# Graph attention over a sparse adjacency on eight cores: another order of the head, other load pieces, a written plan for the codes, other blocks, more adj slots

### What does this kernel compute?

```python
h = jnp.maximum(_layernorm(x, axis=-1), 0.0)            # x: (8192, 64)
Wh, We = h @ W, entity_embs @ W                         # W: (64, 64)
scores = (Wh @ a1)[:, None] + (We @ a2)[None, :]        # (8192, 8192)
e = jnp.where(scores > 0, scores, 0.2 * scores)
e = jnp.where(adj > 0, e, -9e15)                        # adj: (8192, 8192) int32
attention = jax.nn.softmax(e, axis=1)
return x + jax.nn.elu(attention @ entity_embs + h)
```

### What does the change do?

The entities come as four contiguous pieces, and W and a as one small array instead of W and a copy of a for each partition. VectorE's order in the head is another; GpSimd makes three half pieces of the products instead of two whole ones; the least entity score is found by a minimum and not by the maximum of the negated scores. ScalarE does one Exp of a column (`warm`) behind its Sqrt. The codes' step and engine, and the engine of each mask, stand in written lists instead of formulas. There are 11 codes ahead of step 0 instead of 15, the blocks are 8-10-14-16-16 instead of 8-10-12-16-18, there are eight adj slots instead of six, `FIND_AT` is 7 instead of 6, and the first shift is copied behind code 8.

```diff
-BLOCKS = [8, 10, 12, 16, 18]
-ADJ_SLOTS, CODE_SLOTS, W_SLOTS = 6, 28, 8
-POOL_PARTS = [2, 3]
+BLOCKS = [8, 10, 14, 16, 16]
+ADJ_SLOTS, CODE_SLOTS, W_SLOTS = 8, 28, 8
+HP = JP // 2
+POOL_PRODS = [2 * JP, 2 * JP + HP, 3 * JP + HP]
-MASKS_BY, FIND_AT, LEVELS_AT, CHAIN_AT, SPREAD_AT, ROWS_AT = 8, 6, 7, 4, 5, 3
+FIND_AT, LEVELS_AT, CHAIN_AT, SPREAD_AT, ROWS_AT = 7, 7, 4, 5, 3
-EARLY = 15
+CHAIN_AFTER = 8
-CODE_STEP = [-1 if c < EARLY else max(0, c - CODE_SLOTS + 1,
-                                      min(int((c - LAG) / ARRIVAL), FIRST[BLOCK_OF[c]] - MASKS_BY)) for c in range(NJ)]
+CODE_STEP = [-1, -1, -1, -1, -1, -1, -1, -1, -1, -1, -1, 0, 0, 0, 0, 0, 0, 0, 2, 2, 5, 6, 6, 6, 7, 9, 9, 9, 9, 9,
+             9, 10, 10, 14, 14, 14, 15, 15, 16, 16, 18, 19, 19, 19, 19, 20, 24, 24, 25, 26, 26, 27, 27, 29, 29,
+             31, 31, 32, 34, 35, 36, 36, 37, 39]
+CODES_BY = ("AADAADDA" "ADAAADAAAA" "AADDDDADADAAAA" "AADADDDAADAAAAAA" "ADDDADDADAAAADDA")
+MASKS_ON = ("DDPPDPPD" "PPPPPPPPPP" "PPPPPPPPPPPPDP" "PPPPPPPPPPPPPPPP" "DPPPPPPPPDPPPPDP")
+CODE_ON_ACT = [by == "A" for by in CODES_BY]
+MASK_ON_POOL = [on == "P" for on in MASKS_ON]
...
-    ent_in = nc.dram_tensor("ent", [P, NJ, F], F32, kind="ExternalInput").ap()
-    wT_in = nc.dram_tensor("wT", [F, F], F32, kind="ExternalInput").ap()
-    a_in = nc.dram_tensor("a_wide", [F, 2, P], F32, kind="ExternalInput").ap()
+    ent_in = nc.dram_tensor("ent", [PARTS, P, JP, F], F32, kind="ExternalInput").ap()
+    params_in = nc.dram_tensor("params", [F, F + 2], F32, kind="ExternalInput").ap()
...
-            for k in POOL_PARTS:
-                part = slice(k * JP, (k + 1) * JP)
-                pool.wait_ge(ent_here[k], 16)
+            for first in POOL_PRODS:
+                part = slice(first, first + HP)
+                pool.wait_ge(ent_here[first // JP], 16)
...
             act.wait_ge(var_ready, 1)
             nc.scalar.activation(std[:, :], var[:, :], ACT.Sqrt).then_inc(std_ready, 1)
+            act.wait_ge(std_ready, 1)
+            nc.scalar.activation(warm[:, :], std[:, 0:1], ACT.Exp, scale=-1.0)
...
-            copy_shifts(0)
+                if c == CHAIN_AFTER:
+                    copy_shifts(0)
...
             dve.tensor_copy(wa[:, :, :], wa_ps).then_inc(wa_copied, 1)
+            dve.wait_ge(wa_copied, 1)
+            n_prod = multiply(0, JP)
             dve.wait_ge(squared, 1)
             n = done(dve.tensor_reduce(sq_sum[:, :], work[:, :, :], AX.X, ALU.add))
...
-            n_prod = multiply(0)
+            n_prod = multiply(JP, JP)
...
-            n_prod = multiply(1)
+            n_prod = multiply(3 * JP, HP)
...
-                if c == FIRST[1] - 1:
+                if c == 0:
                     climb(1)
                     average()
-                if c == min(FIRST[1], EARLY - 1):
+                if c == CHAIN_AFTER:
                     for k in range(3):
                         shift_chain(0, k)
...
-            pe.transpose(tops_ps, extremes[:, :], ident[:, :]).then_inc(tops_turned, 1)
-            pe.wait_ge(tops_ready, 1)
-            pe.matmul(ext_ps, ones[0:3, :], tops_diag[:, :], start=True, stop=True).then_inc(ext_spread, 1)
+            for k in range(3):
+                last = pe.matmul(tops_ps[:, k, :], extremes[:, k:k + 1], ident[:, :], start=True, stop=True)
+            last.then_inc(tops_turned, 1)
+            pe.wait_ge(tops_ready, 2)
+            pe.matmul(ext_ps, ones[0:1, :], tops[:, :], start=True, stop=True).then_inc(ext_spread, 1)
```

More of the change, by code:

```diff
@@ L24 @@
 JP = NJ // PARTS
-BLOCKS = [8, 10, 12, 16, 18]
-ADJ_SLOTS, CODE_SLOTS, W_SLOTS = 6, 28, 8
-POOL_PARTS = [2, 3]
+BLOCKS = [8, 10, 14, 16, 16]
+ADJ_SLOTS, CODE_SLOTS, W_SLOTS = 8, 28, 8
+HP = JP // 2
+POOL_PRODS = [2 * JP, 2 * JP + HP, 3 * JP + HP]
 ENT_SUMS = [4, 6]
-MASKS_BY, FIND_AT, LEVELS_AT, CHAIN_AT, SPREAD_AT, ROWS_AT = 8, 6, 7, 4, 5, 3
+FIND_AT, LEVELS_AT, CHAIN_AT, SPREAD_AT, ROWS_AT = 7, 7, 4, 5, 3
 CHAIN = 3
 COPY_AT, TURN_AT, MERGE_AT, SCALE_AT = 2, 2, 5, 9
-EARLY = 15
+CHAIN_AFTER = 8
 SHIFT_DOWN_PE, SHIFT_DOWN_ACT = 2.0 ** -63, 2.0 ** -64
-ARRIVAL, LAG = 1.3, 14.0
 FIRST = [sum(BLOCKS[:b]) for b in range(len(BLOCKS) + 1)]
@@ L50 @@
 assert FIRST[-1] == NJ and all(n % 2 == 0 for n in BLOCKS)
-CODE_STEP = [-1 if c < EARLY else max(0, c - CODE_SLOTS + 1,
-                                      min(int((c - LAG) / ARRIVAL), FIRST[BLOCK_OF[c]] - MASKS_BY)) for c in range(NJ)]
-assert all(c - s < CODE_SLOTS for c, s in enumerate(CODE_STEP))
-COUNT_STEP = [max(CODE_STEP[c], FIRST[BLOCK_OF[c] - 1] - ROWS_AT + 1 if BLOCK_OF[c] > 1 else -1) for c in range(NJ)]
[L59 to L88, removed]
+CODE_STEP = [-1, -1, -1, -1, -1, -1, -1, -1, -1, -1, -1, 0, 0, 0, 0, 0, 0, 0, 2, 2, 5, 6, 6, 6, 7, 9, 9, 9, 9, 9,
[5 more added lines that the diff above has]
+MASK_ON_POOL = [on == "P" for on in MASKS_ON]
+assert len(CODE_STEP) == len(CODE_ON_ACT) == len(MASK_ON_POOL) == NJ
+assert all(0 <= s and c - s < CODE_SLOTS for c, s in enumerate(CODE_STEP) if s >= 0)
+COUNT_STEP = [max(CODE_STEP[c], FIRST[BLOCK_OF[c] - 1] - ROWS_AT + 1 if BLOCK_OF[c] > 1 else -1) for c in range(NJ)]
 def codes_at(step):
@@ L137, in build_program @@
         s2 = sb("s2", [P, NJ])
-        s2_neg = sb("s2_neg", [P, NJ])
         v_cols = sb("v_cols", [P, NJ])
@@ L174, in build_program @@
         parity = sb("parity", [P, 2], BF16)
-        wT = sb("wT_sb", [F, F])
-        a_wide = sb("a_sb", [F, 2, P])
+        params = sb("params_sb", [F, F + 2])
+        warm = sb("warm", [P, 1])
         wa = sb("wa", [P, 2, F])
         extremes = sb("extremes", [P, 3])
-        tops = sb("tops", [3, 1])
-        tops_diag = sb("tops_diag", [3, 3])
+        tops = sb("tops", [1, 3])
         ext = sb("ext", [P, 3])
-        s_min = sb("s_min", [P, 1])
+        s_min = ext[:, 2:3]
+        s_min_neg = sb("s_min_neg", [P, 1])
         bin_width = sb("bin_width", [P, 1])
@@ L211, in build_program @@
         wa_ps = dens[1][:, 0:2 * F].rearrange("p (k f) -> p k f", k=2)
-        tops_ps, ext_ps = dens[1][0:3, P:2 * P], dens[1][:, 2 * P:2 * P + 3]
+        tops_ps, ext_ps = dens[1][0:1, 0:3 * P].rearrange("o (k p) -> o k p", k=3), dens[1][:, 3 * P:3 * P + 3]
         ent_sum_ps = acc[1][:, :]
@@ L270, in _ @@
                 part = slice(k * JP, (k + 1) * JP)
-                sp.dma_start(ent[:, part, :], ent_in[:, part, :]).then_inc(ent_here[k], 16)
+                sp.dma_start(ent[:, part, :], ent_in[k]).then_inc(ent_here[k], 16)
             for c in range(NJ):
@@ L300, in _ @@
             pool.wait_ge(wa_copied, 1)
-            for k in POOL_PARTS:
-                part = slice(k * JP, (k + 1) * JP)
-                pool.wait_ge(ent_here[k], 16)
-                pool.tensor_tensor(ent_prod[:, part, :], ent[:, part, :], wa[:, 1:2, :].to_broadcast([P, JP, F]),
+            for first in POOL_PRODS:
+                part = slice(first, first + HP)
+                pool.wait_ge(ent_here[first // JP], 16)
+                pool.tensor_tensor(ent_prod[:, part, :], ent[:, part, :], wa[:, 1:2, :].to_broadcast([P, HP, F]),
                                    ALU.mult).then_inc(pool_prods, 1)
@@ L339, in _ @@
         def _(act):
-            act.dma_start(wT[:, :], wT_in[:, :]).then_inc(params_here, 16)
-            act.dma_start(a_wide[:, :, :], a_in[:, :, :]).then_inc(params_here, 16)
+            act.dma_start(params[:, :], params_in[:, :]).then_inc(params_here, 16)
             act.wait_ge(ident_ready, 1)
@@ L431, in by_half, with multiply @@
                 return cols.rearrange("p (h q) -> p h q", h=HALVES)
-            def multiply(k):
-                part = slice(k * JP, (k + 1) * JP)
-                dve.wait_ge(ent_here[k], 16)
+            def multiply(first, n):
+                part = slice(first, first + n)
+                dve.wait_ge(ent_here[first // JP], 16)
                 return done(dve.tensor_tensor(ent_prod[:, part, :], ent[:, part, :],
-                                              wa[:, 1:2, :].to_broadcast([P, JP, F]), ALU.mult))
+                                              wa[:, 1:2, :].to_broadcast([P, n, F]), ALU.mult))
             def add_up(k):
                 part = slice(k * JP, (k + 1) * JP)
-                if k in POOL_PARTS:
-                    dve.wait_ge(pool_prods, POOL_PARTS.index(k) + 1)
                 return done(dve.tensor_reduce(s2[:, part], ent_prod[:, part, :], AX.X, ALU.add))
@@ L451, in _ @@
             dve.tensor_copy(wa[:, :, :], wa_ps).then_inc(wa_copied, 1)
+            dve.wait_ge(wa_copied, 1)
+            n_prod = multiply(0, JP)
             dve.wait_ge(squared, 1)
             n = done(dve.tensor_reduce(sq_sum[:, :], work[:, :, :], AX.X, ALU.add))
-            dve.wait_ge(wa_copied, 1)
+            after(n_prod)
+            add_up(0)
+            after(n)
+            dve.tensor_scalar(var[:, :], sq_sum[:, :], 1.0 / F, EPS, ALU.mult, ALU.add).then_inc(var_ready, 1)
             dve.wait_ge(centred, 1)
-            after(n)
```

(49 more changed lines are left out.)

### What does the profiler show before the change?

How to read it: one execution, slowest core, us unless ns; L and a number is a source line. 1 busy time by engine, 2 the same in 40 slices (tenths; PEclk the granted TensorE clock), 3 DMA queues, 4 the chain that set the end, 5 groups by cost and what they waited for, 6 DMA issues and landing times.

```text
span 181.9 us, 3089 instructions; the slowest of 8 cores (175.1 to 181.9 us)
## 1 busy us (share of the span) xinstructions
PE 139.5 (77%) x851; PEld 44.6 (25%) x851; DVE 149.5 (82%) x198; ACT 120.9 (66%) x131; POOL 101.9 (56%) x84
## 2 busy tenths in 40 slices
PE   0099176544999929898678799579898999999960
PEld 0056032201323204222132224114223213122220
DVE  0389966899999489959999976999898999998355
ACT  3104561209999727994879996699798976798411
POOL 2039800499229950249952609971970798999000
PEclk9999969755799996999999999999999999999995
DMA  5899999999999996389897899798000000000001
GB/s 138 200 277 345 331 345 337 351 356 297 317 271 249 298 328 260 120 247 303 290 301 254 318 282 302 240 250 325 15 0 4 2 0 0 0 4 0 2 0 58
DMA packets 10400, 36.45 MB, mean 200 GB/s; under 512 B 1232, under 2 KB 1552, under 8 KB 10384
## 3 DMA queue, kind: packets, MB, share of 16 engines
q1 hardware_dynamic: 10224, 36.18, 62.4%
q10 hardware_dynamic: 160, 0.08, 0.2%
HBM read 36.00 MB, written 0.26 MB: 199 GB/s over the span
## 4 chain that ended last, share of the span: by engine, by line
PE 34%; DVE 20%; issue 17%; ACT 11%; DMA 11%; POOL 3%; DVEq 1%; ACTq 1%; POOLq 0%; SPq 0%
PE acc L792 17%; PE dens L805 9%; DVE weights L589 9%; DMA adj_slots<-adj 7%; ACT weights L383 5%; DMA a_sb<-a_wide 4%; ACT codes L353 3%; DVE codes L531 3%; PE spread L763 3%; POOL codes L319 3%; PE acc L721 2%; DVE ladder L509 1%; DVE s L443 1%; PE acc L819 1%; ACT shift_rows L370 1%
## 5 line engine op out<-in xcount | busy, mean ns | idle before, releaser
L319 POOL TENSOR_TENSOR codes<-codes,shift_rows 128x512 int32<-128x512 int32 x60 | 84.1, 1435 | 36.8 <-ACT shift_rows L370 36.8
L383 ACT ACTIVATE weights<-weights,bias_cols 128x1024 f32<-128x1024 f32 x64 | 72.4, 1143 | 20.6 <-DVE weights L589 19.8
L589 DVE SCALAR_TENSOR_TENSOR weights<-u_rows,v_cols,codes 128x1024 f32<-128x1024 f32 x64 | 79.5, 1273 | 1.7 <-DVE codes L576 0.7
L792 PE MATMUL acc<-weights,ent_sb 128*64 128x512 f32 x256 | 67.2, 623 | 9.6 <-ACT weights L383 9.4
L353 ACT ACTIVATE codes<-adj_slots 128x1024 bf16<-128x1024 int32 x36 | 37.1, 1046 | 8.0 <-DMA adj_slots<-adj 8.0
L531 DVE TENSOR_SCALAR codes<-adj_slots 128x1024 bf16<-128x1024 int32 x28 | 28.1, 1008 | 9.9 <-DMA adj_slots<-adj 9.7
L805 PE MATMUL dens<-weights,ones 128*32 128x512 f32 x256 | 34.1, 605 | 0.0
L792 PEld LDWEIGHTS acc<-weights,ent_sb 128*64 128x64 f32 x256 | 16.1, 139 | 43.2 <-issue 42.2
L763 PE MATMUL spread<-codes,ladder 128*64 128x512 bf16 x128 | 22.8, 434 | 3.6 <-DVE codes L531 3.6
L325 POOL TENSOR_TENSOR sums<-sums,ratio 128x512 f32<-128x512 f32 x4 | 4.2, 1042 | 18.2 <-DVE sums L629 11.5
L304 POOL TENSOR_TENSOR weights<-ent_sb,wa 128x1024 f32<-128x1024 f32 x2 | 6.2, 3140 | 9.9 <-DMA ent_sb<-ent 9.9
(11 more groups left out here) (100 smaller groups left out, 85.2 us busy)
## 6 DMA issues: line engine op xcount, KB each, us to landing
adj_slots<-adj SPq DMA_DIRECT2D x64, 512.0 KB, 7.5
ent_sb<-ent SPq DMA_DIRECT2D x4, 512.0 KB, 9.2
xs<-x SPq DMA_DIRECT2D x1, 256.0 KB, 3.4
out<-result SPq DMA_DIRECT2D x2, 128.0 KB, 1.8
a_sb<-a_wide ACTq DMA_DIRECT2D x1, 64.0 KB, 6.9
wT_sb<-wT ACTq DMA_DIRECT2D x1, 16.0 KB, 3.8
```

What stands on the lines that cost most here:

```text
L319: pool.tensor_tensor(slot, slot, shift_rows[:, b % 2, :].bitcast(I32), ALU.add).then_inc(masked_pool, 1)
L383: nc.scalar.activation(w, w, ACT.Exp, bias=bias_cols[:, s:s + 1]).then_inc(weights_ready, 1)
L589: dve.scalar_tensor_tensor(out=weights[:, s % W_SLOTS, :], in0=u_rows[:, :], scalar=v_cols[:, s:s + 1], in1=codes[:, s % CODE_SLOTS, :], o ...
L792: last = pe.matmul(acc[b % 2][h * F:(h + 1) * F, :], ent[:, s, :], weights[:, s % W_SLOTS, h * BANK:(h + 1) * BANK], start=(s == FIRST[b]) ...
```

### What were the times without the change?

| | before |
|---|---|
| time, median of 3 runs | 184.5 us (184.2 to 185.16) |
| the profiled execution | 183.5 us |
| its span, slowest core (6) | 181.9 us (other cores from 175.1) |
| busy: TensorE, VectorE, ScalarE, GpSimd | 139.5, 149.5, 120.9, 101.9 us |
| mean rate of the loads over the span | 200 GB/s |

### Did it help?

Run time went down by 3.7%.

| | before | after |
|---|---|---|
| time, median of 4 runs | 184.35 us (183.84 to 185.16) | 177.69 us (177.06 to 178.21) |
| ratio | | 0.963, 95% interval 0.958 to 0.968 |
| span of the slowest core | 181.9 us | 176.4 us |

The account below looks back on a forecast made before the run. Bounds by stretch: late first exponent, loads to about 63 us, six slots, TensorE from about 130 us. Gains of 2, 5, about 1 and 0 to 2 us sum to 8 to 10 off 184.5: 175 us, range 168 to 182.

Parts of the forecast that it names:

- the middle gain: Between step 11 and step 27: eight slots and an earlier plan remove most waits for adj, giving 5 us.
- Loads as the limit up to 63 us: From the start to about 63 us loads are the limit; full DMA engines deliver the early steps' codes no earlier.
- the early start: At the head: table load and four early codes leave the path, so the first weight comes 3 to 5 us sooner.
- Steps 11 to 27: From 69.36 to 106.87 us, 16 steps go from 2.34 to 2.0 us each, giving 5 us.
- Behind step 27: After 106.87 us TensorE sets the pace; a last block of 16 instead of 18 gives about 1 us.
- the term at step 11: At step 11, whose weights were at 69.36 us: 2 us of the earlier first weight survives.
- The head: Ahead of step 0: its shorter order adds 0 to 2 us of gain, mostly hidden by the loads.
- The way to the other side: Six codes in step 9, seven in step 0: engines behind late tiles starve TensorE, near 188 us; chance of slower 0.11.
- The 4.66 us: At the start, VectorE's three codes take 4.66 us because code 14's load lands late, delaying the first exponent.

### Why was the prediction right on the direction and wrong on where the time came from?

**The outcome.** 175 us were forecast, in a range of 168 to 182; the kernel took 177.69. It was forecast faster and is faster, by 6.7 us instead of 8 to 10. **The main cause is the step from six to eight adj slots**, the buffers that hold loaded adj tiles. The kernel before with eight slots and nothing else took 175.93 us against 183.42 (ratio 0.958, the whole change 0.963); the changed kernel with six slots was no faster than the kernel before (1.010). The forecast had shared the middle gain out between slots and plan; the plan needs the slots, and the slots don't need the plan.

**How two slots do it.** A code is an adj tile turned to bf16, and a step is the work on one tile from its mask to its sums. A load is issued when the code of the tile that holds its slot has been made. With six slots the DMA share fell to 0.77 between 60 and 80 us, and VectorE waited 8.5 us for adj tiles between 60 and 127 us: 3.5 us ahead of step 11, and 2.2 and 2.8 us ahead of the first steps of blocks 2 and 3. As VectorE runs its list in order, such a wait also holds up the exponents behind it, and ScalarE and TensorE with them. The two tiles waited for ahead of blocks 2 and 3 (37 and 52) belong to the block after, so that these waits come from their place in the list and not from a shift that needed them. With eight slots alone VectorE waits 3.4 us for adj tiles in that stretch, in the whole change 1.1 us.

**Loads as the limit up to 63 us: right, and misused.** The forecast held that full DMA engines deliver the tiles for step 11 no earlier, however early step 0 starts, and gave step 11 a lead of 2 us. This was read from the kernel before, where the loads are full from 24 to 60 us (0.96 to 1.00), and the forecast took it for granted that the change leaves them full. **This step failed:** step 11 came 4.0 us later (73.3 against 69.4). The written plan gives code 2 to VectorE, which reaches it only behind the head (the work ahead of step 0), at 28.1 us; the load of tile 10 waits 10.4 us for that slot, and from 24 to 34 us the loads move 228 GB/s instead of 340. The diff held this: code 2 is a D in the list, and with eight slots tile 10 takes over the slot of tile 2. With codes 2, 5 and 6 back on ScalarE the loads were full (337 GB/s) and step 11 came at 69.0 us, level with the kernel before, so that under this plan the 2 us were not there even then; the first Exp was 2.2 to 2.3 us sooner in that profile as well, so that not all of the recovery need be the hole's. They were there under the old plan: step 11 came 1.7 us sooner with eight slots alone and 2.2 us sooner with the new head as well. How little the early start is worth is the part that was foreseen: the first Exp starts 3.3 us sooner (3 to 5 forecast), and nothing of it is left at step 11.

The Trainium skill, page "DMA: Bandwidth & Descriptors", section "Specifications", puts a core's share of the HBM at about 358 GB/s. The traces agree: from 24 to 34 us the kernel before, the one with eight slots alone and the change with codes 2, 5 and 6 on ScalarE moved 337 to 349 GB/s, with the DMA engines busy throughout.

**Steps 11 to 27: right in size, in part by luck.** 2.0 us a step and 5 us of gain were forecast, from 2.34. Measured: 33.0 us for 16 steps, 2.06 each, a gain of 4.5 us. But with eight slots alone these steps took 35.3 us, and 35.4 us in the changed kernel with codes 2, 5 and 6 on ScalarE: a gain of some 2 us. The rest came only in the two profiles of the change, in which step 11 was late, and made good a part of what had been lost ahead of it.

**Behind step 27: mis-sized, 1 us forecast, 5.3 measured.** From step 27 to step 63 the kernel before took 62.9 us and the kernel after 57.6. "TensorE sets the pace" was read from the stretch from 140 to 160 us and carried back to step 27, at 107 us; there VectorE still waited 2.8 us for a tile, up to 110.7 us, and TensorE was busy for only 15.6 of the 20 us from 100 to 120 (18.7 after). With eight slots alone, and the last block still of 18 tiles, it took 58.8 us: 4.1 of the 5.3 us came with the slots, which had been given nothing here, and 1.2 us are left for the smaller last block and all else. That the sum came out close is luck: the term at step 11 was wrong by 6.0 us one way and this one by 4.3 us the other. The three together make step 63 start 5.9 us sooner (163.9 against 169.8), and the time is 6.7 us shorter.

**The head, the early Exp table, the plan and the blocks: off the path or cancelled.** With eight slots in each, the old head with the old plan took 0.958 of the time before, the new head with the old plan 0.963, and both new 0.963 and, once more, 0.967; these can't be told apart. The new plan with the old head took 0.980 (0.971 to 0.989), so that under this plan the new head seems worth 1.2 to 1.6%, and with the old head the plan seems to cost some 2%; the intervals lie close together (0.971 against 0.972 and 0.968 for both new, 0.968 for both old), and which line of the head does it wasn't tried.

**The way to the other side** (the fixed plan lets engines stand behind late tiles, 188 us) didn't come about in the time with eight slots. With six slots five executions of the changed kernel took 184.43 to 190.78 us; how much of that is the plan's doing isn't shown.

**A row misread.** The 4.66 us that three of VectorE's codes took ahead of step 0 were put down to a load that lands late. The row itself shows only 0.63 us of waiting, ahead of the first of them. The last section shows what ran beside them.

### What carries over to other kernels?

Where a load is issued by the release of its slot, look for stretches in which the DMA engines aren't full while an engine waits for a tile; try the number of slots alone before any new order of work. When work moves to another engine, follow not only that engine's list but also which load its result releases, and when the engine will reach it: here one early tile, given to an engine that was busy with something else, held up the whole load queue for 10.4 us. A limit read from one stretch holds for that stretch.

### What did the runs show of the hardware?

A code on VectorE took 0.68 us in most rows, but up to 1.8 us while GpSimd masked. Rows of the timeline of the kernel before, without and with masks of GpSimd beside the codes:

```profile
32.26 2.01 DVE L531 TENSOR_SCALAR codes<-adj_slots 128x1024 bf16<-128x1024 int32 x3
...
34.40 12.42 POOL L319 TENSOR_TENSOR codes<-codes,shift_rows 128x512 int32<-128x512 int32 x8 [12.12 <-ACT shift_rows L370]
...
34.90 4.66 DVE L531 TENSOR_SCALAR codes<-adj_slots 128x1024 bf16<-128x1024 int32 x3 [0.63 <-DMA adj_slots<-adj]
```

Three codes took 2.01 us alone and 4.66 us beside the masks, which begin at 34.40 us. The Trainium skill, page "SBUF — State Buffer", section "Who interferes with whom", says that a VectorE instruction in a two-port mode and a GpSimd instruction shut each other out of a shared pair of ports for a whole instruction. The rows agree with that if the codes run in such a mode, which no row shows; no run here took the masks away to test it.

A table load in ScalarE, 1.28 us long, cost just that on the path: from the start of the first exponent to the start of its Exp 2.64 us passed before (39.48 to 42.12), 1.36 us after (37.50 to 38.86).
